# The copy of u for the second group moves from step 15 to step 14 in ScalarE's order

## The diff under test

In the ScalarE program of a unit, copy_u(i, 1) no longer stands at the head of step 15. It stands in step 14 (NS is 16), behind the first decay issued there and ahead of the chunk emptied there. The copy for the first group of the next unit, at the head of step 31, stays.

```diff
                 if s + LEAD == STEPS and ahead:
                     current_nega(i + 1)
-                if s == NS - 1:
-                    copy_u(i, 1)
-                elif s == STEPS - 1 and ahead:
+                if s == STEPS - 1 and ahead:
                     copy_u(i + 1, 0)
                 if go:
                     decay(*nxt, 0)
+                if s == NS - 2:
+                    copy_u(i, 1)
                 for m in todo[:1]:
                     take_chunk(i, p, m)
                 if go:
                     decay(*nxt, 1)
```

## The computation

```python
def mamba_block(x, ip_w, cw, cb, xp_w, dtp_w, dtp_b, A_log, Dp, op_w):
    xi, z = jnp.split(jnp.einsum('bsd,ed->bse', x, ip_w), 2, axis=-1)
    ...                                     # causal convolution of 4 taps over xi
    xi = jax.nn.silu(conv.transpose(0, 2, 1))
    dt, Bm, Cm = jnp.split(jnp.einsum('bse,fe->bsf', xi, xp_w), [DR_, DR_ + DS_], axis=-1)
    dt = jax.nn.softplus(jnp.einsum('bsr,er->bse', dt, dtp_w) + dtp_b)
    dA = jnp.exp(dt[..., None] * -jnp.exp(A_log))
    dBu = dt[..., None] * Bm[:, :, None, :] * xi[..., None]      # u = dt * xi
    # h = dA * h + dBu along the positions, y = sum over 16 states of h * C
    y = (ys.transpose(1, 0, 2) + xi * Dp) * jax.nn.silu(z)
    return jnp.einsum('bse,de->bsd', y, op_w)

for l in range(4):
    h = h + mamba_block(rmsnorm(h, norm_w[l]), ...)
```

## Where the time went without the edit

| what | value |
|---|---|
| time, median of 3 runs | 2406.98 us (2406.1 to 2411.4) |
| profiled execution | 2410.63 us, its span 2408.7 us |
| busy: TensorE (PE) | 2148.2 us, 89% |
| busy: VectorE (DVE) | 2155.7 us, 89% |
| busy: GpSimd (POOL) | 1898.2 us, 79% |
| busy: ScalarE (ACT) | 1613.8 us, 67% |
| granted clock of TensorE, mean | 0.951 |

### One profiled run, no edit

How to read it: one execution, slowest core, us unless ns; L and a number is a source line. 1 busy time by engine, 2 the same in 40 slices (tenths; PEclk the granted TensorE clock), 3 DMA queues, 4 the chain that set the end, 5 groups by cost and what they waited for, 6 DMA issues and landing times. The chain is left out here.

```text
span 2408.7 us, 22949 instructions
## 1 busy us (share of the span) xinstructions
PE 2148.2 (89%) x6128; PEld 1097.4 (46%) x6128; DVE 2155.7 (89%) x2329; ACT 1613.8 (67%) x2652; POOL 1898.2 (79%) x1202
## 2 busy tenths in 40 slices
PE   7698989898999999899989898989899997777988
PEld 5344535353545454444445353535354543333433
DVE  1799999999999999999999999999999999975552
ACT  4768595868686867777686859586868675433432
POOL 0589898999999898989898989899998989940000
PEclk9798999999999999999999999999999999888999
DMA  2443434544344444444434445443544444400000
GB/s 79 160 154 129 158 138 147 182 144 157 110 186 159 145 145 155 157 158 143 162 139 157 146 142 185 148 149 109 197 157 139 158 139 157 147 35 0 9 9 18
DMA packets 89026, 319.75 MB, mean 133 GB/s; under 512 B 14720, under 2 KB 19264, under 8 KB 88896
## 3 DMA queue, kind: packets, MB, share of 16 engines
q1 hardware_dynamic: 86256, 318.23, 37.6%
q10 hardware_dynamic: 2640, 0.06, 0.1%
HBM read 314.97 MB, written 3.28 MB: 132 GB/s over the span
## 5 line engine op out<-in xcount | busy, mean ns | idle before, releaser
L414 POOL TENSOR_TENSOR arena<-arena 128x1152 f32<-128x1152 f32 x512 | 1349.0, 2635 | 182.8 <-DVE arena L846 182.7
L846 DVE TENSOR_TENSOR_SCAN arena<-arena,ps 128x576 f32<-128x576 f32 x1024 | 1331.0, 1336 | 9.3 <-POOL arena L380 4.4
L506 PE MATMUL ps<-arena,ident 128*128 128x512 f32 x2048 | 1068.1, 636 | 117.6 <-POOL arena L414 109.0
L838 DVE TENSOR_TENSOR ps<-ps,arena 128x576 f32<-128x576 f32 x1024 | 719.7, 749 | 42.9 <-ACT ps L706 42.9
L506 PEld LDWEIGHTS ps<-arena,ident 128*128 128x128 f32 x2048 | 380.1, 197 | 508.6 <-issue 251.7
L698 ACT ACTIVATE arena<-dt,nega 128x575 f32<-128x575 f32 x512 | 379.6, 764 | 0.4
L698 ACT ACTIVATE arena<-arena,nega 128x575 f32<-128x575 f32 x512 | 377.4, 764 | 0.8 <-DVE arena L846 0.5
L496 PE MATMUL ps<-xn,w_in 128*128 128x288 f32 x1024 | 308.2, 428 | 21.5 <-ACT sz L602 14.0
L496 PEld LDWEIGHTS ps<-xn,w_in 128*128 128x128 f32 x1024 | 198.2, 198 | 193.3 <-issue 50.7
L464 PE MATMUL ps<-wexp,conv_diag 128*128 128x288 f32 x992 | 259.8, 405 | 0.0
L380 POOL TENSOR_TENSOR arena<-arena 128x128 f32<-128x128 f32 x512 | 236.5, 462 | 0.1
(11 more groups left out here) (160 smaller groups left out, 1862.3 us busy)
## 6 DMA issues: line engine op xcount, KB each, us to landing
arena<-bc_rows SPq DMA_DIRECT2D x512, 576.0 KB, 4.4
w_in<-in_w_dram SPq DMA_DIRECT2D x4, 1024.0 KB, 5.0
w_out<-out_w_dram SPq DMA_DIRECT2D x4, 512.0 KB, 4.1
arena<-w_dram SPq DMA_DIRECT2D x2, 1024.0 KB, 6.3
outT_dram<-arena SPq DMA_DIRECT2D x8, 256.0 KB, 2.0
h<-xT_dram SPq DMA_DIRECT2D x2, 768.0 KB, 8.8
bc_rows<-rstd SPq DMA_DIRECT2D x16, 72.0 KB, 1.6
h<-xT_dram SPq DMA_DIRECT2D x2, 256.0 KB, 4.9
```

Of the source, the lines that this page charges most:

```text
L414: nc.gpsimd.tensor_tensor(t[:], t[:], row, ALU.mult).then_inc(c_mul, 1)
L506: mm = nc.tensor.matmul(y_ps[:, lo:lo + MAIN], ident[:], st[s % SLOTS][:, e, 0:MAIN], start=n == 0, stop=n == NS - 1)
L838: nc.vector.tensor_tensor(dbu[:, at], u_ps[:, at], Bs[:, s % ROWS, :], ALU.mult).then_inc(dbu_ok, 1)
L846: nc.vector.tensor_tensor_scan(st[s % SLOTS][:, e, :], dA[s % SLOTS][:, e, :], dbu[:, T * e:T * e + T], 0.0, ALU.mult, ALU.add).then_inc(s ...
```

## Measured

Change in run time: -0.25%.

The kernel with the copy in step 14 takes 2402.32 us, the median of 8 runs (2398.66 to 2403.97); the kernel before took 2407.6 us over 8 runs (2404.79 to 2411.4). The ratio is 0.9975 with a 95% interval of 0.9964 to 0.9986, so the change gains about 5.3 us.

A forecast was written before the change was run, and what follows sets the result against it. VectorE was taken to bound the kernel; 6 to 9 us over 15 units plus 0 to 5 us in the last made about 9 us, 2407 - 9 = 2398 us, 8 times in 10 between 2387 and 2404.

The forecast's parts named there:

- the direction: Whole kernel: faster by over 0.2%, chance 0.68; within 0.2%, 0.27; slower by over 0.2%, 0.05.
- the first half of the mechanism: Steps 14 to 16: the earlier copy delays neither chunk nor TensorE, and VectorE's wait of 2.48 us vanishes.
- The copy fits in front of the convolution chunk that ScalarE empties in step 14 and delays nobody.: Step 14: the 1.02 us copy ends at about 1165.6, before the chunk is there at 1166.44.
- The gate of step 17 will wait for TensorE's state sum.: Step 17: VectorE arrives at about 1172.7 and waits for the first half of step 15's sum, ending near 1174.5.
- A unit therefore keeps 0.4 to 0.6 us, 6 to 9 us over 15 units.: All units but the last: each keeps 0.4 to 0.6 us of its 2.48 us wait, 6 to 9 us in all.
- The last unit adds 0 to 5 us.: Last unit: its longest wait, 5.6 us, shrinks as TensorE has fewer layer chunks there; 0 to 5 us gained.
- The first unit: Not priced apart; the forecast gave 0.4 to 0.6 us to a unit over 15 units and priced only the last separately.
- the stated range: Whole kernel: between 2387 and 2404 us, 8 times in 10.
- Slower by ScalarE standing in the copy's wait: Step 14: late step-15 product holds up ScalarE and TensorE's next chunk, 1.02 us in 15 units, 2422 us; held unlikely.
- All 43 us back: Gate of step 17: TensorE's chain does not bind, so nearly the whole copy wait is gained, 2366 us; held unlikely.
- VectorE bounding the kernel: Whole kernel: VectorE sets the time, running products and scans back to back at 3.82 us a step.

## Looking back

### Why the prediction had the direction and the first half of the mechanism, and 9 us of gain where 5.3 came

The main cause of the outcome: in the 14 middle units the period of a unit (from one step to the same step of the next), 127.6 us before and 127.7 us after, is set by a loop over GpSimd, TensorE and ScalarE that does not contain the copy of u, so VectorE's removed wait came back as waits at its gates (where it multiplies the sums of states that TensorE has finished). Only the first unit, whose 125.2 us are VectorE's own work, and the last kept part of it. With the early copy in those two units alone the kernel took 2402.85 us against 2407.7; with it in the other 14 alone it took 2409.4.

- *The copy fits in front of the convolution chunk that ScalarE empties in step 14 and delays nobody.* Right. The copy ran at 1157.99 to 1159.00, the chunk was emptied at 1159.91, and the way from there to TensorE's sum of states for step 15 kept its 7.11 us. VectorE's wait for the copy fell from 42.9 to 1.6 us in all.
- *The gate of step 17 will wait for TensorE's state sum.* Right. It waits 1.97 us in most units where it had waited for nothing, and the unit shown keeps 0.5 us at that point, as forecast (0.4 to 0.6).
- *A unit therefore keeps 0.4 to 0.6 us, 6 to 9 us over 15 units.* This step failed. What was read at the gate of step 17 was taken for what the unit keeps. VectorE came back to the gate of the second group, in step 1 of the next unit, early and waited there, 0.20 to 0.85 us where in the middle units it had been 0 to 0.3. The middle units kept nothing: 12 of them took 1531.2 us before and 1532.8 us after. When the gate of step 17 was moved one step later, out of TensorE's way, the kernel took 2406.25 us, not measurably less than before, and VectorE waited for TensorE 23.1 us at its scans instead. When 2.2 us were taken from GpSimd's work in each unit, leaving out most of one addition, the kernel took 2383.0 us with the early copy and 2391.1 us with the late one; so GpSimd's work was in what held both.
- *The last unit adds 0 to 5 us.* Inside the range: about 2 us. From the last unit's step 15 to the end two traces with the late copy there have 349.5 and 347.8 us, two with the early one 347.5 and 346.0, so two traces of a kind differ nearly as much as the kinds do. In the kernels before and after, the copy wait of 5.6 us went; the gate of step 17 took 1.87 us of it and the last gate waited 6.71 us instead of 5.39.
- *The first unit* had no term of its own. It kept 2.9 us: from its step 15 to that of the next unit it is 125.2 us with the early copy, 128.1 us with the late one (in the kernel with the early copy in the middle alone). It has no output chunk in steps 16 and 17, and its gate waited 0.17 us. So 2.9 + 2.0 = 4.9 us of the 5.3 us measured are found, in two units, against the 9 us forecast over sixteen. That the measured gain lies within the stated range is in part luck: the first unit gave several times its share, and the 14 middle ones gave nothing.
- *Slower by ScalarE standing in the copy's wait*, at 2422 us: did not happen; ScalarE waited 0.2 us before its copies in all. *All 43 us back*, at 2366 us: did not happen either.

The prediction began with VectorE bounding the kernel because it runs back to back. The Trainium skill, Perfetto Trace Analysis, section Identifying the Most-Contended Engine, likewise takes the engine with the highest occupancy as the one to optimize first. Among the engines that it judges by occupancy VectorE is that one here (2155.7 us busy, GpSimd 1898.2), and the measurement decides otherwise: a wait of about 2.4 us taken from each middle unit of VectorE moved the period by nothing, while 2.2 us taken from GpSimd, 79% busy, moved it by 1.1 to 1.5 us.

What stays open: which waits tie the last leg of the loop, from the chunk of step 14 over the dt chunks and the softplus to the next multiplication on GpSimd, to 41.3 us in some units and 41.9 in others. And the later gate together with the shorter addition, at 2385.3 us, shows that VectorE's own pace was not reached, without showing what would have to go next.

### What to carry to other kernels

In a pipeline over several engines, measure the period between the same instruction in neighbouring units before pricing a wait: a wait is worth something only if it lies in the loop that sets this period, and an engine that is busy 89% of the time with one wait a unit need not be in it. Look for the loop by the marks where each engine last waits for another, and compare the legs between them before and after: one that stays the same to hundredths of a microsecond when the suspect moves does not contain it, and one that shrinks with the period when its own work is cut is part of what sets it. Then compare the period with the work of the busiest engine in one unit: here 125.2 us of 127.6, so 2.4 us a unit is the most that VectorE's waits can give. Price the first and the last unit by themselves, as they lack some of the work of the others and a change can gain there alone.

### What the runs showed of the hardware

The granted clock of TensorE differed between two executions that have the same order of work in the first unit, and with it the time to the next. In the kernel before the second unit's step 15 came 271.44 - 139.48 = 131.96 us after the first unit's; in the kernel with the late copy in the first and the last unit it was 128.07 us. Windows of the kernel before (busy us of each engine, then the granted clock as a share of 2.4 GHz, DMA share, GB/s):

```profile
core 0: us, PE busy (x) PEld busy (x) DVE busy (x) ACT busy (x) POOL busy (x), PEclk, DMA share, GB/s
145.00:155.00 10.00, 6.99 (x13) 2.61 (x12) 10.00 (x12) 9.28 (x10) 6.39 (x5) 0.84 0.30 115
155.00:165.00 10.00, 10.00 (x27) 3.83 (x26) 10.00 (x12) 2.14 (x4) 7.07 (x6) 0.82 0.18 64
...
175.00:185.00 10.00, 8.15 (x14) 2.79 (x14) 9.41 (x11) 9.04 (x16) 6.08 (x4) 0.70 0.42 157
185.00:195.00 10.00, 10.00 (x25) 5.34 (x24) 8.50 (x9) 9.79 (x14) 9.17 (x6) 0.79 0.29 98
```

The same windows with the late copy in the outer units:

```profile
145.00:155.00 10.00, 6.89 (x17) 2.45 (x16) 10.00 (x12) 8.48 (x9) 6.54 (x5) 1.00 0.22 73
155.00:165.00 10.00, 10.00 (x32) 4.22 (x29) 10.00 (x12) 4.58 (x9) 7.74 (x5) 1.00 0.39 112
...
175.00:185.00 10.00, 7.93 (x17) 3.74 (x17) 10.00 (x12) 9.79 (x14) 9.23 (x6) 0.83 0.29 118
185.00:195.00 10.00, 9.21 (x28) 4.69 (x26) 10.00 (x12) 9.97 (x21) 10.00 (x6) 1.00 0.33 118
```

With TensorE busy 6.99 and 6.89 us of the first ten, the clock fell to 0.84 in one execution, part of the window at 1.2 GHz, and stayed at 2.4 GHz in the other; where it fell, VectorE waited 1.49 and 0.60 us at two scans and 1.92 us at the next gate. The difference of 3.9 us between these two profiles is not one of the kernels' making; a third trace with the late copy there, the one with the short addition, has 128.09 us. The Trainium skill, TensorE: Matmul & The Clock Gate, section What's actually happening, says that the slower rate is the default, that activity releases it, and that the point of the transition varies. These two traces, which part at nearly equal activity, do not contradict that; no run here shows what sets the point.
